# Feed-forward stage: tokens in natural order, row maxima put in order by a ScalarE copy

**Trace summary.** How to read it: one execution, slowest core, us unless ns; L and a number is a source line. 1 busy time by engine, 2 the same in 40 slices (tenths; PEclk the granted TensorE clock), 3 DMA queues, 4 the chain that set the end, 5 groups by cost and what they waited for, 6 DMA issues and landing times. The chain is left out here.

```text
span 1876.5 us, 33405 instructions
## 1 busy us (share of the span) xinstructions
PE 1769.6 (94%) x10524; PEld 1549.9 (83%) x10524; DVE 1445.8 (77%) x2947; ACT 1238.9 (66%) x2362; POOL 1114.7 (59%) x696
## 2 busy tenths in 40 slices
PE   4999999999999999999999999999999469999997
PEld 4788888887888888888888888888888458889987
DVE  3889888987898889879978898888889455565543
ACT  2777777776777777777777777777777235444442
POOL 3666666665666566656665666666665244555544
PEclk7999999999999999999999999999999789999999
DMA  3322322232223222322232233222222211222211
GB/s 102 84 76 77 79 80 68 68 81 80 69 80 95 81 75 68 91 69 68 69 95 70 80 84 92 69 68 68 80 73 74 85 40 40 52 51 58 60 28 34
DMA packets 76679, 134.24 MB, mean 72 GB/s; under 512 B 19296, under 2 KB 45920, under 8 KB 76512
## 3 DMA queue, kind: packets, MB, share of 16 engines
q1 hardware_dynamic: 75328, 131.15, 26.5%
q10 hardware_dynamic: 1184, 1.05, 0.2%
HBM read 56.36 MB, written 8.70 MB: 35 GB/s over the span
## 5 line engine op out<-in xcount | busy, mean ns | idle before, releaser
L454 ACT ACTIVATE probs<-ps_slot,neg_max 128x640 f32<-128x640 f32 (+7 forms) x512 | 379.1, 742 | 124.0 <-DVE neg_max L540 114.6
L540 DVE CUSTOM_DVE_ANT_0 ps_slot<-ps_slot,causal 128x640 f32<-128x640 f32 (+7 forms) x512 | 387.1, 756 | 49.1 <-PE ps_slot L57 47.3
L691 PE MATMUL ps_turn<-ident,probs 128*128 128x128 f32 x2304 | 340.8, 277 | 18.0 <-DVE x_t L597 5.9
L691 PEld LDWEIGHTS ps_turn<-ident,probs 128*128 128x128 f32 x2304 | 256.9, 141 | 52.8 <-DVE x_t L597 7.6
L418 POOL TENSOR_TENSOR q<-rot_q,q 128x1024 fp32r<-128x1024 f32 x64 | 153.9, 2405 | 237.9 <-ACT q L471 237.9
L55 PE MATMUL ps_slot<-k,q 128*128 128x512 f32 (+3 forms) x768 | 283.5, 369 | 2.3 <-DVE rot_q L556 1.4
L56 PE MATMUL ps_slot<-k,q 128*128 128x512 f32 (+3 forms) x768 | 266.4, 347 | 0.0
L57 PE MATMUL ps_slot<-k,q 128*128 128x512 f32 (+3 forms) x768 | 266.0, 346 | 0.0
L410 POOL TENSOR_TENSOR swapped_q<-swapped_q,rope 128x1024 f32<-128x1024 f32 x64 | 163.9, 2561 | 77.9 <-DMA swapped_q<-unrot_q 77.8
L418 POOL TENSOR_TENSOR k<-rot_k,k 128x1024 fp32r<-128x1024 f32 x64 | 153.3, 2395 | 87.5 <-ACT k L471 86.4
L410 POOL TENSOR_TENSOR swapped_k<-swapped_k,rope 128x1024 f32<-128x1024 f32 x64 | 153.7, 2401 | 55.6 <-DMA swapped_k<-unrot_k 55.5
(11 more groups left out here) (159 smaller groups left out, 4527.4 us busy)
## 6 DMA issues: line engine op xcount, KB each, us to landing
swapped_k<-unrot_k SPq DMA_DIRECT2D x128, 256.0 KB, 3.6
swapped_q<-unrot_q SPq DMA_DIRECT2D x128, 256.0 KB, 3.6
inv_b<-inv_rows SPq DMA_DIRECT2D x64, 512.0 KB, 4.8
x_rows<-in_L_attn_x SPq DMA_DIRECT2D x8, 512.0 KB, 5.0
y_t<-y_sum SPq DMA_DIRECT2D x8, 512.0 KB, 5.2
row_b<-r_rows SPq DMA_DIRECT2D x16, 256.0 KB, 4.1
y_in<-y_t SPq DMA_DIRECT2D x7, 512.0 KB, 6.1
x_row<-in_L_attn_x SPq DMA_DIRECT2D x7, 512.0 KB, 7.3
```

The lines of the kernel that those rows point to most:

```text
L454: act.activation(probs_tile(t), score_tile(name, head, i), ACT.Exp, scale=-1.0, bias=neg_max[:, head.par, t:t + 1], accum_out=sums[:, head ...
L540: dve.tensor_tensor_reduce(tile, tile, causal[:, T - WIDTH[t]:T], -1.0, UNSEEN, ALU.add, ALU.min, neg_max[:, head.par, t:t + 1]).then_inc( ...
L691: last = pe.transpose(bank[:, at:at + P], probs_tile(t)[:, j * P:(j + 1) * P], ident[:, :])
```

**Old kernel.**

| what | before |
|---|---|
| time, median of 3 runs | 1880.42 us (1880.22 to 1883.98) |
| time of the profiled execution | 1878.56 us |
| span of the profiled execution | 1876.5 us |
| TensorE (PE) busy | 1769.6 us, 94% |
| VectorE (DVE) busy | 1445.8 us, 77% |
| ScalarE (ACT) busy | 1238.9 us, 66% |
| GpSimd (POOL) busy | 1114.7 us, 59% |
| PE busy and granted clock from 1650 to 1700 us | 47.91 of 50 us, 0.97 |

**Reference program.**

```python
def _L0_ffn_ref(x, gamma_x, gamma_slot, slot_embeds, w1, w2):
    ...
    xn = rms_norm(x, gamma_x)
    se = rms_norm(slot_embeds, gamma_slot)
    logits = jnp.einsum('bsd,etd->bset', xn, se)
    dispatch = jax.nn.softmax(logits, axis=1)           # over the tokens
    slots = jnp.einsum('bsd,bset->betd', xn, dispatch)
    h = jax.nn.gelu(slots @ w1, approximate=False)
    processed = h @ w2
    combine = jax.nn.softmax(logits.reshape(b, s, e * t), axis=-1)   # over the slots
    return jnp.einsum('bnd,bsn->bsd', processed.reshape(b, e * t, d), combine)
x = _layernorm(x + _L0_attn_ref(x, ...), axis=-1)
x = _layernorm(x + _L0_ffn_ref(x, ...), axis=-1)
```

**Change tried.**

`z_t` is filled in natural token order, and tiles of the logits and of `comb` are plain slices. The row maxima still come back from DRAM as 4p + t; a ScalarE copy per half (`order_row`) puts them in order into a new buffer `row_n`, which the subtraction reads. The signs of both sets of maxima are kept the other way round, so the column maxima are stored as the reduction leaves them. The loads of batch b + 2 also wait until the column maxima have landed. `input_rows` is cut into halves, each ahead of its half of `sub_rows`; `copy_proc` goes ahead of `turn_peaks`; TensorE's wait for `zt_lo` goes behind the third quarter of the output sum.

```diff
-        def by_token(cols, t):
-            return cols.rearrange("q (p t) -> q t p", t=4)[:, t % 4, :]
+        def token_cols(t):
+            return slice(t * P, (t + 1) * P)
...
             def spread_peaks(b, par, first):
-                wait_apart(sp, peak_made, b + 1, sp_ticks)
-                sp.dma_start(c_rows[par, :].rearrange("(p c) -> p c", c=NC), peak[:, par, :])\
+                wait_apart(sp, peaked, b * NC + NC, sp_ticks)
+                sp.dma_start(c_rows[par, :].rearrange("(p c) -> p c", c=NC), neg_peak[:, par, :])\
...
             def spread_rows(b, par, half, first):
...
-                    wait_apart(sp, subbed, b * 2 * NC - NC * (1 - half), sp_ticks)
+                    wait_apart(sp, row_ordered[half], b, sp_ticks)
...
                 if ahead:
                     wait_apart(sp, added1, b * 2 + 2, sp_ticks)
+                    wait_apart(sp, peak_landed, b * 16 + 16, sp_ticks)
                     load(b + 2)
...
             def sub_rows(b, par, half, first):
-                wait_apart(pool, row_landed[half], b * 16 + 16, ticks)
+                wait_apart(pool, row_ordered[half], b + 1, ticks)
...
                     pool.tensor_tensor(comb[:, c, half_cols(half)], logits[par][:, c, half_cols(half)],
-                                       row_b[:, half, :], ALU.add).then_inc(subbed, 1)
+                                       row_n[:, half, :], ALU.subtract).then_inc(subbed, 1)
...
                 for half in range(2):
+                    if ahead:
+                        input_rows(b + 1, 1 - par, half, first)
                     sub_rows(b, par, half, first)
-                if ahead:
-                    input_rows(b + 1, 1 - par, first)
...
             def split_zt(half, made, value, src, done):
                 act.wait_ge(made, value)
-                act.activation(z_t[:, 0, half_cols(half)].rearrange("d (p t) -> d p t", t=4),
-                               src.rearrange("d (t p) -> d p t", t=4), ACT.Copy).then_inc(done, 1)
+                act.activation(z_t[:, 0, half_cols(half)], src, ACT.Copy).then_inc(done, 1)
+
+            def order_row(b, half, first):
+                act.wait_ge(row_landed[half], b * 16 + 16)
+                if not first:
+                    act.wait_ge(subbed, b * 2 * NC - NC * (1 - half))
+                act.activation(row_n[:, half, :].rearrange("q (t p) -> q t p", t=4),
+                               row_b[:, half, :].rearrange("q (p t) -> q t p", t=4), ACT.Copy)\
+                   .then_inc(row_ordered[half], 1)
...
+                order_row(b, 0, first)
                 split_slot_in(b)
                 gelu(b, 0)
                 gelu(b, 1)
+                order_row(b, 1, first)
...
                 for c in range(NC):
                     find_peak(b, par, c)
+                if not first:
+                    copy_proc(b - 1)
                 turn_peaks(b, par)
-                if not first:
-                    copy_proc(b - 1)
...
                     last = pe.transpose(tile_bank(t)[:, c * P:(c + 1) * P],
-                                        by_token(logits[par][:, c, half_cols(t // 4)], t), ident[:, :])
+                                        logits[par][:, c, token_cols(t)], ident[:, :])
...
                         last = pe.matmul(out_bank(q)[:, i * D1:(i + 1) * D1],
-                                         by_token(comb[:, c, half_cols(q // 2)], t), proc[:, c, :],
+                                         comb[:, c, token_cols(t)], proc[:, c, :],
                                          start=c == 0, stop=c == NC - 1)
...
                     z_transposes(1 - par, 1, turn("z1"), z_turned)
-                    pe.wait_ge(zt_lo, b * 2 + 1)
                 if not first:
                     pe.wait_ge(combed, b * 2 * NC)
                     sum_out(2)
+                if ahead:
+                    pe.wait_ge(zt_lo, b * 2 + 1)
                 turn_slots(b)
```

More of the change, by code:

```diff
@@ L827, in ffn_block @@
         row_b = s.sb("row_b", [P, 2, BANK], F32)
+        row_n = s.sb("row_n", [P, 2, BANK], F32)
         slot_row = s.sb("slot_row", [P, NC, D], F32)
@@ L843, in ffn_block @@
         peak = s.sb("peak", [P, 2, NC], F32)
-        neg_row = s.sb("neg_row", [P, 2, NT], F32)
+        row_peak = s.sb("row_peak", [P, 2, NT], F32)
         inv_slot = s.sb("inv_slot", [P, NC], F32)
@@ L871, in ffn_block @@
         row_landed = [s.sem(f"row_landed{h}") for h in range(2)]
+        row_ordered = [s.sem(f"row_ordered{h}") for h in range(2)]
         subbed, combed = s.sem("subbed"), s.sem("combed")
@@ L938, in spread_rows @@
                 own = r_rows[par:par + 1, half_cols(half)]
-                sp.dma_start(own.rearrange("a (p t) -> p (a t)", t=4), neg_row[:, par, half_tiles(half)])\
+                sp.dma_start(own.rearrange("a (p t) -> p (a t)", t=4), row_peak[:, par, half_tiles(half)])\
                   .then_inc(row_stored[half], 16)
@@ L1028, in output_rows, with input_rows @@
                                        rstd[:, 1, t:t + 1], ALU.add, ALU.mult).then_inc(out_made, 1)
-            def input_rows(b, par, first):
+            def input_rows(b, par, half, first):
                 if not first:
-                    wait_apart(pool, added2, b * 4 - 4, ticks)
-                for t in range(NT):
+                    wait_apart(pool, added2, b * 4 - 4 - 2 * (1 - half), ticks)
+                for t in range(NT // 2 * half, NT // 2 * (half + 1)):
                     last = pool.tensor_scalar(x1[par][:, t, :], res[:, t, :], neg_mean[:, 0, t:t + 1],
@@ L1056, in _ @@
                 first_norm(0, first_normed, half_tiles(half))
-            input_rows(0, 0, True)
+            for half in range(2):
+                input_rows(0, 0, half, True)
             ahead_of_one, per_batch = Steps.at + 7, 7 + 3
@@ L1159, in add1 @@
                 dve.wait_ge(in_landed, b * 32)
-                dve.wait_ge(x1_made, b)
+                dve.wait_ge(x1_made, b * 2)
                 dve.wait_ge(tokens_turned, b * 2 - (1 - half))
@@ L1181, in split_zt @@
                 dve.wait_ge(made, value)
-                out = z_t[:, :, half_cols(half)].rearrange("d a (p t) -> d a p t", t=4)
-                dve.tensor_tensor(out[:, 1, :, :], src.rearrange("d (t p) -> d p t", t=4), f32(out[:, 0, :, :]),
+                dve.tensor_tensor(z_t[:, 1, half_cols(half)], src, f32(z_t[:, 0, half_cols(half)]),
                                   ALU.subtract).then_inc(done, 1)
@@ L1198, in find_row_peak @@
                 tile = tile_bank(t).rearrange("q (c p) -> q p c", c=NC)
-                dve.tensor_tensor_reduce(tile, tile, peak_b[:, :].rearrange("q (p c) -> q p c", c=NC), -1.0, UNSEEN,
-                                         ALU.add, ALU.min, neg_row[:, par, t:t + 1]).then_inc(row_peaked, 1)
+                dve.tensor_tensor_reduce(tile, tile, peak_b[:, :].rearrange("q (p c) -> q p c", c=NC), 1.0, -UNSEEN,
+                                         ALU.subtract, ALU.max, row_peak[:, par, t:t + 1]).then_inc(row_peaked, 1)
             def scale_slots(b):
@@ L1222, in add2 @@
                 dve.wait_ge(out_summed, b * 4 + (q + 1))
-                dve.wait_ge(x1_made, b + 1)
+                dve.wait_ge(x1_made, b * 2 + (q // 2 + 1))
                 dve.wait_ge(out_made, b * NT + 1)
@@ L1267, in batch @@
                     find_peak(b, par, c)
-                turn_peaks(b, par)
                 if not first:
                     copy_proc(b - 1)
+                turn_peaks(b, par)
                 if ahead:
@@ L1323, in _, with y_tokens @@
             pe.wait_ge(consts, 6)
+            def y_tokens(half, t):
+                return y_in[:, half_cols(half)].rearrange("d (p t) -> d t p", t=4)[:, t, :]
             def token_transposes(half, bank, done):
                 for t in range(4):
-                    last = pe.transpose(bank[:, t * P:(t + 1) * P], by_token(y_in[:, half_cols(half)], t), ident[:, :])
+                    last = pe.transpose(bank[:, t * P:(t + 1) * P], y_tokens(half, t), ident[:, :])
                 last.then_inc(done, 1)
```

**Forecast.** TensorE was taken to set the feed-forward stage's time. 59 us from the output sum, about 7 from the wait and 1 or 2 from turned tiles, together some 67, less 5 taken back, left about 62: 1818 us, between 1807 and 1836.

**After the run.** The edit saved 3.6% of the run time.

| | before | after |
|---|---|---|
| median time | 1880.78 us (4 runs, 1880.22 to 1883.98) | 1813.96 us (4 runs, 1811.31 to 1817.95) |
| ratio | | 0.9643, 95% interval [0.9622, 0.9664] |
| time and span of the profiled execution | 1878.56 and 1876.5 us | 1814.32 and 1812.4 us |
| PE busy over the span | 1769.6 us | 1704.0 us |

What follows compares the result with a forecast made beforehand.

Steps and rivals of the forecast that it cites:

- the stationary operand of the output sum: Feed-forward output sum: read with a stride of four, 0.238 us a pass; contiguous, it would match the slot sum's 0.122 us.
- the sum itself: Output sum, 64 passes a batch: 15.2 us would become 7.8, so 7.4 us saved in each of eight batches, 59 us.
- The moved wait: Before the output sum's third quarter: TensorE's 1.16 us wait for the split of z gets filled, about 7 us over six batches.
- where the copies would cost: Two new ScalarE copies a batch, some 0.6 us each, in gaps; with the loads 0.5 to 1 us a batch, 5 us.
- The loads: Loads starting after the peaks landed would free VectorE of much of its 3.05 us wait, but push towards the row maxima's stores.
- The feared way to end slower: Later loads delay row maxima 11 us a batch, ScalarE withholds the slot copy; seven batches lose 77 us, 1890 us; slower 0.02.
- the turned tiles: Turned tiles in the feed-forward stage: perhaps 1 or 2 us more gained in all.

**Why the prediction was right in its time, and where its steps were not.**

**The main cause is the stationary operand of the output sum.** It was argued that the sum's weight loads, read with a stride of four fp32 elements, made its passes twice as long as those of the slot sum of the same shape, and that TensorE sets the time. That held. With that one read put back to stride four in the changed kernel, and all else kept, 32 passes went back from 3.74 to 7.63 us, the feed-forward stage from 326.2 to 383.2 us, and the kernel to 1874.66 us, against 1813.96 for the change. That is 57 of the 62.8 us by which the stage had become shorter. The mechanism and its place were right. The forecast was 1818 us, 62 less than before; the measurement 1813.96, 66.8 less. That the two lie so close is partly luck: the gains were larger than forecast and so were the losses.

**A term a little too small: the sum itself.** 7.4 us a batch were forecast from the slot sum's 0.122 us a pass, 59 us in eight batches. The three pieces of a batch fell from 7.62, 4.00 and 3.89 to 3.74, 1.95 and 1.95 us, so 7.87 us; a pass takes 0.117 us in the long piece. In seven batches, and 7.8 us in the last, that is 62.9 us.

**The moved wait: right.** TensorE's 1.16 us wait for the split of z (`z_t`) was to be filled by the third quarter of the output sum, for 7 us over six batches; it is gone from the timeline of every batch. All the moves without the new order (this wait, the later loads, the earlier column maxima, the halves of `input_rows`) brought 13.5 us, 9.3 of them in the feed-forward stage; the new order without the moves brought 52.7, and 48.5 in the stage.

**The step that failed: where the copies would cost.** Two copies of 0.6 us were put into gaps of ScalarE, with the first of them, ahead of the slot copy, as the risk, and 5 us in all were taken back for that and the loads. A copy takes 1.14 us; it reads SBUF with a stride of four, where the copies of the same shape that were there before, out of PSUM, take 0.6. In the loop the first one delays nothing on TensorE's path: the slot copy behind it still waits for TensorE, 0.53 us, and TensorE not for it. The second, behind the GELUs, costs there, and both cost in the last batch. In the loop it delays the table load, an exponential and the shift of the logits, for which TensorE waits 0.58 us a batch, 3.5 us over six; the wait stands in every kernel that was run with the copies and in neither of the two without, the kernel before and the one with the moves alone. In the last batch GpSimd's second subtraction starts 5.3 us after the output sum that used to release it (1787.75 against 1782.43; before, at 1844.50, directly after the sum's end at 1844.32), so the output rows of the batch before come late, and VectorE waits 8.05 us for them. Of these 5.3 us GpSimd stands 3.23 for the second copy. For the other 2.1 it is still at its first subtraction, until 1784.53, which had itself started 1.4 us after its row maxima had landed (1779.54 against 1778.12), behind the first copy. So the 15.6 us that the sums lose in that part (7.8 in its loop pieces, 7.8 in the last sum) brought only 10.3. The chain of work that ended last runs through the second copy there. With the sum put back to stride four, where GpSimd is free in time, the same subtraction starts 5.2 us after the sum, and with the moves but without the copies 0.2 us. What another place for the copies would save was not run; 3.2 us is the most of GpSimd's lateness that the second one's place accounts for.

**The loads: a reason that does not hold.** The loads of batch b + 2 were to wait so that the shorter sum would not run into the late landing of the column maxima. With that wait alone taken out, the kernel took 1820.46 us; VectorE waited up to 2.0 us for the landing again, but a batch took 34.88 us against 34.86: the slot sums of two tiles cover it. Only the first batch, which has no output sum, gained by the wait, 1.6 us where TensorE stood for its first row maxima. Where the rest of the moves was missing too, the landing did count: there a batch was 1.7 to 2.0 us longer, 1.16 of it the wait for the split of z, and 0.6 us lost ahead of the fourth tile. The feared way to end slower, later loads that hold up the row maxima, did not come: their broadcast landed 3.0 to 4.0 us after it was issued, 3.2 to 4.5 before.

**The sum.** In six batches of the loop 47.2 us from the output sums and 7.0 from the wait, less 3.5 for the shift, make 50.7 of the 52.8 measured. Two small terms are left. The tile loop's step went from 1.37 to 1.33 us, some 2 us in 48 tiles, as the 1 or 2 us that were forecast for the turned tiles. And in three batches of the kernel before the granted clock was at 0.50 of full speed (1.2 GHz instead of 2.4) for some microseconds of the third and fourth quarter, 1623 to 1626 us in one of them, after TensorE had stood 1.16 us for the split of z and taken up its work again at 1621.07; these batches took 43.86 us instead of 43.45, 1.2 us in all. The wait alone does not bring that drop: the other three batches, and all six of the kernel with the new order but without the moves, had the same wait and stayed at 1.00, as did the loop of the changed kernel. All these terms together are about 1 us more than the 52.8 measured; that was not traced. Of the losses 5 us were forecast; 3.5 in the loop and 5.3 at the end came, and the larger gain of the sums paid for it.

**What to carry to other kernels.**

When two matmul groups of the same shape differ in mean time, compare the strides of their stationary operands first: here, moving the permutation from the 32 tiles that TensorE loads per batch into two copies of the row maxima on an engine with idle time traded 7.87 us of the bottleneck for two copies of 1.14 us, which cost 0.58 us a batch in the loop and a few at the end. Two fp32 elements of stride would have been nearly free here, three and four were not, so a stride needs to be made small, not always one. Place such a copy by what stands behind it in its engine's order, in the last batch too, and not by the idle time in front of it.

**What the runs showed of the hardware that was not expected.**

- The stationary load is nearly flat to a stride of two fp32 elements and then grows: 191, 196, 261 and 329 ns for strides of one to four, and 3.74, 3.94, 5.74 and 7.63 us for 32 passes. The Trainium skill (SBUF — State Buffer, the note on cachelines in the section Door 1) states that SBUF is read in lines of 16 bytes and that a line needs at least two hits to keep full bandwidth; with the stride of two the trace agrees. Counted by such lines, at a stride of two every element shares its line with a neighbour, at three every second one, at four none; of what a stride of four adds to 32 passes, 3.89 us, a stride of two added 0.2 and a stride of three 2.0, half of it. The same note puts the stride that is free at four fp32 elements: here three and four cost, and the measurement decides.
- A stride of four stretches the transposes, which stand as one record each, far less than the fp32 matmuls, which stand as two: the turned tiles' weight load fell from 208 to 141 ns, but their matmul only from 291 to 276, and a step of the tile loop, four transposes and eight passes, by 0.04 us. Why it is so little was not tested.
- ScalarE's copy of 128x512 took 1.14 us when it read SBUF with a stride of four, and 0.595 us when it read PSUM contiguously. Out of PSUM a stride cost nothing: in the kernel before, the same copy read in steps of 128 elements and took 0.594 us. A copy that reads SBUF contiguously was not run. The Trainium skill (ScalarE: Activation LUTs, What ACT_TABLE_LOAD costs) gives 186 ns plus 0.833 ns an element, 612 ns for 512 elements as an estimate from that page: the contiguous copy agrees, the strided one takes nearly double.
